# Attention loop: split the merged-weight units in two, move the norms one pair later, and keep the sums of |w| off the ends of turns

### What does this kernel compute?

```python
cq = _t5_layer_norm(x @ w_dq, gamma_q);  q = cq @ w_uq            # 16 heads
ckv_kr = x @ w_dkv;  ckv = _t5_layer_norm(ckv_kr[..., :CKV], gamma_kv)
kv = ckv @ w_ukv                                                  # 4 groups of keys and values
attn = jax.nn.softmax(where(causal, -inf, scores), axis=-1)
out = jnp.einsum('bgrqk,bgkv->bgrqv', attn, v_states) ...
return out @ w_o
# feed-forward
s = jnp.clip(jnp.mean(jnp.abs(w)), EPS, None)
w_dq = jnp.clip(jnp.round(w / s), -1.0, 1.0) * s
```

### What was edited?

A unit's two products are issued two steps apart: the first at step 28 + 4u, with the wait for the copy of unit u - 1, the second at step 30 + 4u. VectorE copies the unit at step 31 + 4u; before it was at step 29 + 4u. Sums and weigh of a turn n >= 4 go from the second to the third step after its last pair, spread and normed from the fourth to the fifth. A sum of |w| is no longer placed on a turn's last pair or on the one ahead of it; it moves on to the next free step that is not a diagonal one either.

```diff
-UNIT_AT = {28 + 4 * u: u for u in range(64)}
+UNIT_AT = {28 + 4 * u + 2 * half: (u, half) for u in range(64) for half in range(2)}
 SUM_AT = {}
 for _k in range(48):
     _at = 20 + 16 * _k // 3
-    while _at in SUM_AT or PAIRS[_at].diag:
+    while _at in SUM_AT or PAIRS[_at].diag or PAIRS[_at].last or PAIRS[_at + 1].last:
         _at += 1
     SUM_AT[_at] = _k
...
-            k_ = LAST_OF[n_] + 2 if n_ >= 4 else EARLY + 3 * n_
+            k_ = LAST_OF[n_] + 3 if n_ >= 4 else EARLY + 3 * n_
             SUMS_AT.setdefault(k_, []).append(n_)
             SPREAD_AT.setdefault(k_ + 2, []).append(n_)
...
-                def unit(u):
+                def unit(u, half):
                     h, k = u // 4, u % 4
                     if k == 0:
-                        e.wait_ge(pool2, c("pool2", "wo", 2 * h + 1))
-                    if u:
+                        e.wait_ge(pool2, c("pool2", "wo", 2 * h + half))
+                    if u and not half:
                         e.wait_ge(dve2, c("dve2", "wp", u - 1))
-                    else:
+                    elif not half:
                         e.wait_ge(dve1, c("dve1", "negB", 1))
                         e.wait_ge(pool1, c("pool1", "wuv"))
-                    for half in range(2):
-                        i = e.matmul(bank(6), ..., start=half == 0, stop=half == 1)
-                    i.then_inc(pe2, 1)
-                    c.up("pe2", "wunit", u)
+                    i = e.matmul(bank(6), ..., start=half == 0, stop=half == 1)
+                    if half:
+                        i.then_inc(pe2, 1)
+                        c.up("pe2", "wunit", u)
...
                     if k in UNIT_AT:
-                        unit(UNIT_AT[k])
+                        unit(*UNIT_AT[k])
...
                     for n in SUMS_AT.get(k, ()):
                         weigh(n)
-                    if k - 1 in UNIT_AT:
-                        wunit(UNIT_AT[k - 1])
+                    if UNIT_AT.get(k - 1, (0, 0))[1]:
+                        wunit(UNIT_AT[k - 1][0])
                     if k in SUM_AT:
                         wsums(SUM_AT[k])
```

More of the change, by code:

```diff
@@ L651, in values @@
                     c.up("pe2", "pv", k)
-                def unit(u):
+                def unit(u, half):
                     h, k = u // 4, u % 4
                     if k == 0:
-                        e.wait_ge(pool2, c("pool2", "wo", 2 * h + 1))
-                    if u:
+                        e.wait_ge(pool2, c("pool2", "wo", 2 * h + half))
+                    if u and not half:
                         e.wait_ge(dve2, c("dve2", "wp", u - 1))
-                    else:
+                    elif not half:
                         e.wait_ge(dve1, c("dve1", "negB", 1))
                         e.wait_ge(pool1, c("pool1", "wuv"))
-                    for half in range(2):
-                        i = e.matmul(bank(6), wuvb[:, (h // 4 * 2 + half) * P:(h // 4 * 2 + half + 1) * P],
-                                     wob[(2 * h + half) % 4][:, k * 512:(k + 1) * 512], start=half == 0, stop=half == 1)
-                    i.then_inc(pe2, 1)
-                    c.up("pe2", "wunit", u)
+                    i = e.matmul(bank(6), wuvb[:, (h // 4 * 2 + half) * P:(h // 4 * 2 + half + 1) * P],
+                                 wob[(2 * h + half) % 4][:, k * 512:(k + 1) * 512], start=half == 0, stop=half == 1)
+                    if half:
+                        i.then_inc(pe2, 1)
+                        c.up("pe2", "wunit", u)
                 def sums(n):
```

### Where does the old version spend its time?

How to read it: one execution, slowest core, us unless ns; L and a number is a source line. 1 busy time by engine, 2 the same in 40 slices (tenths; PEclk the granted TensorE clock), 3 DMA queues, 4 the chain that set the end, 5 groups by cost and what they waited for, 6 DMA issues and landing times.

```text
span 1067.1 us, 16761 instructions; the slowest of 8 cores (1049.6 to 1067.1 us)
## 1 busy us (share of the span) xinstructions
PE 982.8 (92%) x5248; PEld 472.3 (44%) x5248; DVE 678.0 (64%) x986; ACT 475.5 (45%) x541; POOL 282.5 (26%) x172
## 2 busy tenths in 40 slices
PE   1678878999999999999999999999999999999996
PEld 1566644444333333334444444444444444444442
DVE  0478867676667667654888875555557997442444
ACT  1056566788899998994344111111111641000001
POOL 1777543121222222200010022222224214422200
PEclk9899868888999999999999999999999999999999
DMA  9999911888799999966788554444446804744033
GB/s 277 345 338 333 342 43 43 270 266 277 253 312 300 290 274 322 307 207 189 275 285 283 195 192 142 144 152 155 158 158 220 289 36 162 271 151 140 33 158 158
DMA packets 33634, 233.35 MB, mean 219 GB/s; under 512 B 3728, under 2 KB 4880, under 8 KB 5648
## 3 DMA queue, kind: packets, MB, share of 16 engines
q1 hardware_dynamic: 30672, 220.75, 61.4%
q10 hardware_dynamic: 2736, 10.49, 2.8%
q0 software_dynamic: 144, 1.05, 0.3%
HBM read 219.69 MB, written 12.58 MB: 218 GB/s over the span
## 4 chain that ended last, share of the span: by engine, by line
PE 81%; DMA 6%; DVE 5%; issue 4%; ACT 2%; POOL 1%; DVEq 0%; SPq 0%; ACTq 0%; POOLq 0%
PE ps L803 19%; PE ps L890 16%; PE ps L624 12%; PE ps L648 11%; PE ps L749 9%; DMA ring<-x_pc 6%; PE ps L860 4%; PE ps L664 3%; PE ps L504 2%; ACT e L1427 1%; DVE ring L1153 1%; DVE hTi L1258 1%; PE ps L686 1%; PE ps L576 1%; PE ps L554 1%
## 5 line engine op out<-in xcount | busy, mean ns | idle before, releaser
L1427 ACT ACTIVATE e<-ps,negB 128x1024 bf16<-128x1024 f32 (+2 forms) x288 | 289.3, 1040 | 44.5 <-PE ps L624 31.2
L469 POOL TENSOR_SCALAR wq<-ring 128x2048 bf16<-128x2048 int32 x64 | 127.0, 1994 | 410.1 <-DVE ring L1153 198.6
L803 PE MATMUL ps<-xqA,wq 128*128 128x512 bf16 x1024 | 222.0, 379 | 1.2 <-ACT xqA L1460 1.2
L624 PE MATMUL ps<-q,kf 128*128 128x512 bf16 (+1 forms) x576 | 173.4, 377 | 13.8 <-ACT e L1427 8.6
L648 PE MATMUL ps<-e,zt 128*128 128x512 bf16 (+1 forms) x576 | 169.6, 378 | 2.9 <-ACT e L1427 2.3
L890 PE MATMUL ps<-wq,hT 128*128 128x512 bf16 x768 | 165.9, 379 | 0.0
L803 PEld LDWEIGHTS ps<-xqA,wq 128*128 128x128 bf16 x1024 | 100.1, 98 | 121.3 <-issue 1.6
L458 POOL CAST wob<-ring 128x2048 bf16<-128x2048 f32 x32 | 61.0, 1908 | 231.0 <-DMA ring<-wo_pc 108.8
L1491 ACT ACTIVATE rl<-ps 128x512 f32<-128x512 f32 x64 | 38.2, 597 | 179.2 <-PE ps L803 163.4
L890 PEld LDWEIGHTS ps<-wq,hT 128*128 128x128 bf16 x768 | 75.1, 98 | 90.6
L749 PE MATMUL ps<-wp,q 128*128 128x512 bf16 x512 | 112.3, 379 | 0.0
(11 more groups left out here) (160 smaller groups left out, 1028.5 us busy)
## 6 DMA issues: line engine op xcount, KB each, us to landing
ring<-w_pc SPq DMA_DIRECT2D x128, 1024.0 KB, 7.1
ring<-x_pc SPq DMA_DIRECT2D x32, 1024.0 KB, 13.6
ring<-wo_pc SPq DMA_DIRECT2D x32, 1024.0 KB, 10.0
out_own<-y SPq DMA_DIRECT2D x7, 1024.0 KB, 4.0
y<-x_own SPq DMA_DIRECT2D x5, 1024.0 KB, 10.2
y<-x_dram ACTq DMA_DIRECT2D x4, 1024.0 KB, 9.7
x_dram<-yt ACTq DMA_DIRECT2D x3, 1024.0 KB, 11.5
yt<-x_own SPq DMA_DIRECT2D x2, 1024.0 KB, 23.7
```

Source lines behind the costliest of these rows:

```text
L469: p.tensor_scalar(wq[n % 8][:], ringi[SLOT[("wf", n)]][:], 1.0, -1.0, op0=ALU.min, op1=ALU.max).then_inc(pool4_, 1)
L624: i = e.matmul(ps[:, at0 + o_:at0 + o_ + w], Kf[:, ko:ko + P], rhs, start=True, stop=not p_.diag)
L803: i = e.matmul(bank(bnk), wq[n % 8][:, k % 4 * 512 + b * P:k % 4 * 512 + (b + 1) * P], ap3(xqA, half * 4 * D + k * P, [[OWN * D, P], [D, 4 ...
L1427: a.activation(E[k % 3][:, 0:p_.width], ps[:, at0:at0 + p_.width], AF.Exp, scale=CSC, bias=negB[:, p_.n:p_.n + 1]).then_inc(act2, 1)
```

### How long did it take before?

| what | value |
|---|---|
| time, median of 3 runs | 1068.62 us (1057.37 to 1171.83) |
| the profiled execution's own time | 1068.78 us |
| its span on the slowest core (core 5) | 1067.1 us |
| spans of the 8 cores | 1049.6 to 1067.1 us |
| busy over the span: PE, DVE, ACT, POOL | 92%, 64%, 45%, 26% |
| 200 to 220 us: ACT busy, granted clock | 14.68 of 20 us, 0.81 |
| 300 to 350 us: PE, ACT, DVE busy | 47.20, 45.62, 34.67 of 50 us, clock 1.00 |
| 350 to 400 us: PE, ACT, DVE busy | 47.58, 46.78, 32.87 of 50 us, clock 1.00 |
| 480 to 520 us: ACT busy | 17.13 of 40 us |

### What was predicted before the run?

The attention loop was taken as bound by ScalarE's exponentials, 1.05 us a pair. Stalls of 39 + 7 us, +46, less a gain of 10 make +36, shaded to +31: 1100 us, range 1078 to 1114.

### What happened to the run time?

The kernel now needs 5.9% more time.

The changed kernel takes 1131.14 us (median of 4 runs, 1123.64 to 1153.86) against 1068.01 us for the kernel before. The ratio is 1.0586, with a 95% interval of 1.0533 to 1.0639: slower by 5.9%, about 63 us. The expected times were counted from the level of 1068 us; the first four experiments' times stand at 1059, so their ratios are also turned into times at 1068.

What follows compares the result with a forecast made beforehand.

Steps and rivals of the forecast that it cites:

- The main cause: Attention loop: VectorE's copy of a unit, now with one step instead of three pairs, comes late and stalls TensorE; +46 us.
- The wait itself: Step 2 of 17 turns: sum of |w| ahead of the copy, done at 5.3 us, wanted at 2.6; TensorE stalls 2.7 us.
- What a wait costs ScalarE: ScalarE, at most two pairs ahead, loses about 2.3 us in 17 turns (39 us), about 1.2 in six (7 us).
- The gain: Attention loop: split units and moved norms win back 0.18 us for some 46 units, a little at turns' ends: 8 to 12 us.
- The shading: On the sum: +36 us cut to +31, since some stalls will be partly hidden.
- The other side: VectorE runs the sums early enough for the copies, only the gain is left: 1059 us; chance of within 2% is 0.29.

Runs made afterwards that it cites:

- the first four experiments: Changed kernel with copy ahead of weigh (1.0094), old sum places (1.0390) or ten extra products per stall (1.0530); kernel before with later norms, new places, no split (1.0059).

### Why was the prediction right in its direction and wrong in its size?

**The main cause, forecast and shown.** The kernel is slower because TensorE now waits for VectorE's copy of a unit. The split left one step between the unit's second product and the next unit's first product, which needs the copy done. In 23 of the 32 turns VectorE takes weigh (the reciprocal of the row sums, then the product dg) and a sum of |w| of 2.28 us before that copy. On one core TensorE waits 23 times for it, 51.2 us in all, where it never did before, and ScalarE, which bounds the loop, idles 87.5 us instead of 24.0. With the copy moved ahead of weigh, and nothing else changed, the loss falls from 5.9% to 0.9%; with the sums kept directly behind a copy, everything else of the change in place, the time is 0.996 of before. The four kernels with the split line up by their waits:

| split kernel | TensorE's wait for copies (core 3, last row core 1) | ratio to before |
|---|---|---|
| as changed | 51.2 us | 1.0586, again 1.0599 |
| sums in their old places | 34.7 us | 1.0390 |
| copy ahead of weigh | 13.9 us | 1.0094 |
| sums directly behind a copy | 2.8 us | 0.9961 |

From the last row to the first, 0.0625 x 1060 = 66 us of time go with 48.4 us more of waiting: 1.37 us for each us.

**The wait itself: right.** The forecast counted 17 turns with a stall of 2.7 us and six with a shorter one. The places that the rule gives make the same count, 17 turns that start at a step divisible by four and six others, and the trace has exactly these 23 waits. The 17 last 2.0 to 3.5 us, 2.45 on average; most are of 2.33 us, in part because dg took 0.69 us as a rule and the forecast used its mean of 0.87. The six last 0.7 to 2.9 us, 1.6 on average; the two longest are those in which a second sum comes before the copy as well. The chain that was laid out, row sums, reciprocal, dg, sum of |w|, copy, is in the trace link by link.

**What a wait costs ScalarE: too small. This is the first step that failed.** The forecast said that ScalarE is two pairs ahead, so that a stall of 2.7 us costs it 2.3, and a shorter one 1.2: 39 + 7 = 46 us in all. In the trace the idle times of ScalarE that directly follow the 23 waits add up to 63.0 us, 51.9 behind the 17 (3.05 each) and 11.1 behind the six (1.85 each); that is the growth of its idle time, 63.5 us. A wait costs ScalarE more than its own length, not less. Where the clock stayed up (12 waits) the idle time is on average 0.15 us longer than the wait: at a wait of 2.33 us ScalarE had 1.41 us of work left and not two pairs, and when the copy came TensorE still had four products to issue before the next scores, which took 1.61 us.

**The clock: missing from the sum.** Where the clock fell (11 waits) the idle time is on average 0.91 us longer than the wait, up to 1.46 us: a wait of 3.50 us cost 4.96. From these figures the clock's share on that core can be estimated: 11 x (0.91 - 0.15) = 8 us of the 63. An experiment agrees: with 210 useless products put into the stalls the granted clock stayed at 0.985 to 0.990 and the ratio fell from 1.0599 to 1.0530, about 7 us of time. The Trainium skill, page "TensorE: Matmul & The Clock Gate", Part 1, says that a TensorE left idle falls from 2.4 to 1.2 GHz until it has been busy again. The trace agrees, with two score products at 1.06 us after stalls with which the clock fell and 0.59 after others.

**The gain: far too large. This is the second step that failed.** The forecast took 8 to 12 us off for the split and the later norms, from a gap of 0.18 us of ScalarE at each unit and "a little at the ends" of turns. With the sums kept directly behind the copies, so that the stalls are gone and the split and the later norms remain, the gaps at the units did vanish. But a turn's end had new gaps of 0.25 and 0.37 us, and a turn of 16 pairs became shorter by 0.1 us only (17.45 us against 17.55). That kernel's ratio is 0.9961 with an interval of 0.9920 to 1.0001, and ScalarE's idle time on one core is 26.5 us against 27.2: a gain of some 1 to 4 us at most, and none is shown beyond the noise. That the later norms and spread make the new gaps is argued from their place in the turn, and no run shows it by itself; the later norms and new places without the split cost 0.6%.

**The shading: without ground.** The sum of +36 us was cut to +31 because some stalls would be partly hidden. None of the numbers before the change said so, and ScalarE lost more than TensorE waited, 63.0 against 51.2 us. Stalls of 63 us in place of 46, next to no gain in place of 10, and 5 us of shading are the difference between +31 and the measured +63.

**The other side** was that VectorE would run the sums early enough for the copies to be in time. In the 23 turns it could not: weigh waits for row sums of the same step, and the sum stands behind weigh in VectorE's order.

### What carries over to other kernels?

When work is split so that its result is ready later, count the steps from there to where it is next wanted, and lay out what stands before the consumer in its engine's order in every phase of the loop: a long instruction without waits (here 2.28 us) is harmless until it comes to stand between a wait and a result that another engine needs. Put such instructions directly behind the urgent ones. And size a stall of the feeding engine at its wait, plus the work it must still issue before the next result for the engine that bounds the loop, less the work which that engine still has in hand (2.33 + 1.61 - 1.41 = 2.53 us here), plus what the clock takes back.

### What did the runs show of the hardware?

- After 3.50 us without a product TensorE was granted 0.66 of its clock over a stretch of 10 us, against 1.00 before and after it. Of eleven waits of 2.33 us on core 3 six went with a fall to 0.50 (428.41 us: two score products 1.06 us) and five did not (232.19 us: 0.59 us). With the waits of the kernel with the copy ahead of weigh, 0.2 to 2.3 us on that core, it never fell. Over 190 to 560 us core 3 had a mean of 0.95 in the changed kernel and 1.00 before. Adding 210 products to keep TensorE busy made the kernel faster by 0.7%.
- The same VectorE multiplication dg took 0.69 us as a rule, but 1.86 us where a GpSimd cast that had begun first ran beside it (from 398.84 us for 1.89 us, on core 0). That lengthened the stall behind it from 2.33 to 3.50 us. The Trainium skill, page "SBUF — State Buffer", section "SBUF: two separate sides", says that a VectorE instruction with two SBUF inputs and a GpSimd one block each other out of a shared port pair. The row agrees, dg ending 0.55 us after the cast.
